# A transformer stack with six tiles in flight, shifts and value blocks moved by DMA, and a new order on every engine

## What was changed

A round now spans six tiles: the finish of T, the feed-forward of T+1, the attention of T+2, the k projection, values and transposes of T+3, the entry and q projection of T+4, and the row shift of T+5. The shifts of both layers are transfers from SBUF to SBUF, on SyncE's queue. The values of a tile are two products of 128 rows; ten transfers lay the rows out in windows. One of the two rotary additions goes to GpSimd. The tables are scaled once for each layer, and the loop is unrolled by eight rounds. Every engine's list has a new order. The core of the diff (what is left out: the semaphore names, the unchanged bodies in the new form with an offset, the weight loads):

```diff
+        def rounds(e, first, one_round):
+
+            for T in range(first, 0):
+                one_round(T, T % TPB, None)
+            with e.Fori(0, DEPTH) as L:
+                with e.Fori(0, BATCH - 1) as b:
+                    for r in range(TPB):
+                        one_round((L * BATCH + b) * TPB + r, r, None)
+                for r in range(TPB):
+                    one_round((L * BATCH + (BATCH - 1)) * TPB + r, r, L)
+
+        quads = lambda t: t.rearrange("p (j t) -> p j t", t=P)
+        row = lambda t: H[:, t, :].rearrange("p a d -> p (a d)")
...
+            def enter(off):
+
+                t, s = T + off, (r + off) % 2
+                if isinstance(T, int):
+                    wait(e, "v_ready", 2 * t)
+                wait(e, "gelu_ready", 3 * t - 6)
+                wait(e, "in_shifted%d" % s, parity_count(IN_DMAS, t, s))
+                e.sem_inc(S["pe_step"], 1)
+                e.transpose(PS_MIX[1][:, 3 * P:], SHIFTED_IN[s][:, :], IDENT[:, :]).then_inc(S["xsT_ps"], 1)
...
+            def values(off, h):
+
+                t, s = T + off, (r + off) % 2
+                if h == 0:
+                    if not isinstance(T, int):
+                        e.wait_ge(S["h_ready"], t - 1)
+                else:
+                    wait(e, "hm_ready", t - 1)
+                e.sem_inc(S["pe_step"], 1)
+                e.matmul(PS_MIX[h][:, :], TILE_T[s][:, :], Wqkv[:, 2 * INNER + 512 * h:2 * INNER + 512 * h + 512],
+                         start=True, stop=True).then_inc(S["v_ps"], 1)
...
+            deep = lambda off: not isinstance(T, int) or T + off >= 0
+            if deep(2):
+                scores(2)
+            if deep(3):
+                project(3, 1)
+                values(3, 0)
+                values(3, 1)
+            if deep(2):
+                p_transposes(2, 0)
+                p_transposes(2, 1)
+            if deep(1):
+                xn_transpose(1)
+            if deep(2):
+                pv(2, 0)
+                pv(2, 1)
+            if deep(3):
+                qk_transposes(3, 0, 0)
+            if deep(1):
+                ff_up(1)
+            if deep(3):
+                qk_transposes(3, 0, 1)
+            enter(4)
+            if deep(2):
+                o_transposes(2)
+            project(4, 0)
+            if deep(2):
+                out_project(2)
+            if deep(3):
+                qk_transposes(3, 1, 0)
+                qk_transposes(3, 1, 1)
+                masks(3)
+            if deep(1):
+                ff_down(1)
...
+            def copy_v(off, h):
+
+                t, s = T + off, (r + off) % 2
+                if h == 0 and (not isinstance(t, int) or t >= 1):
+                    wait(e, "v_spread%d" % (1 - s), parity_count(V_DMAS, t - 1, 1 - s))
+                wait(e, "v_ps", 2 * t + (h + 1))
+                e.activation(V_ROWS[s][:, h, :], PS_MIX[h][:, :], ACT.Copy).then_inc(S["v_ready"], 1)
...
+            deep = lambda off: not isinstance(T, int) or T + off >= 0
+            if deep(2):
+                exps(2)
+            if deep(3):
+                copy_v(3, 0)
+            if deep(2):
+                copy_p(2, 0)
+                copy_p(2, 1)
+            if deep(3):
+                square(3, 1)
+                copy_v(3, 1)
+            if deep(1):
+                gates(1)
+            if deep(3):
+                keys_before(3)
+                copy_qk(3, 0, 0)
+            leave_first(4)
+            if deep(2):
+                copy_o(2, 0)
+            if deep(3):
+                copy_qk(3, 0, 1)
+            if deep(2):
+                copy_o(2, 1)
+            square(4, 0)
+            if deep(3):
+                copy_qk(3, 1, 0)
+                copy_qk(3, 1, 1)
...
+            def residual(off):
+
+                t, s = T + off, (r + off) % 2
+                wait(e, "wo_ps", t + 1)
+                e.tensor_tensor(MID[s][:, 0:2, :].rearrange("p k d -> p (k d)"), row(h_tile(T, off)), PS_MIX[1][:, 0:P],
+                                ALU.add).then_inc(S["hm_ready"], 1)
+
+            def stats(off):
+
+                t, s = T + off, (r + off) % 2
+                wait(e, "mid_shifted%d" % s, parity_count(MID_DMAS, t, s))
+                e.bn_stats(STATS[:, :], MID[s][:, 0:3:2, :])
...
+            deep = lambda off: not isinstance(T, int) or T + off >= 0
+            if deep(0):
+                finish(0)
+            if deep(2):
+                row_max(2)
+            if deep(1):
+                stats(1)
+            if deep(3):
+                normed(3, 0)
+            if deep(1):
+                xn(1)
+            if deep(2):
+                row_sum(2)
+            if deep(1):
+                xn_affine(1)
+            if deep(2):
+                sum_inverse()
+            if deep(3):
+                square_sums(3, 1)
+            if deep(2):
+                att_out(2)
+            if deep(3):
+                new_tables(3, 1)
+                turn_sin(3, 1)
+                turn_cos(3, 1).then_inc(S["turned"], 1)
+                add_turned(1)
+                normed(3, 1)
+            if deep(1):
+                hidden(1)
+            square_sums(4, 0)
+            if deep(2):
+                residual(2)
+            new_tables(4, 0)
+            turn_cos(4, 0)
+            turn_sin(4, 0).then_inc(S["turned"], 1)
...
+            def add_turned(off, i):
+
+                t = T + off
+                wait(e, "turned", 2 * t + (i + 1))
+                e.sem_inc(S["pool_step"], 1)
+                e.tensor_tensor(TURN_COS[:, i, :], TURN_COS[:, i, :], TURN_SIN[:, i, :], ALU.add).then_inc(S["summed"], 1)
...
+            deep = lambda off: not isinstance(T, int) or T + off >= 0
+            if deep(3):
+                add_turned(3, 0)
+            if deep(1):
+                rstd(1)
+            if deep(3):
+                norms(3, 1)
+            norms(4, 0)
+
+        def sp_round(e, T, r, L):
+
+            def spread_v(off):
+
+                t, s = T + off, (r + off) % 2
+                wait(e, "v_ready", 2 * t + 2)
+                e.sem_inc(S["sp_step"], 1)
+                wait(e, "o_ps", t - 1)
+                e.sem_inc(S["sp_step"], 1)
+                for h in range(2):
+                    for w in range(1, NWIN):
+                        e.dma_start(V_WINDOWS[s][64 * h:64 * h + 64, w, :], V_ROWS[s][WIN * (w - 1):WIN * (w + 1), h, :])\
+                            .then_inc(S["v_spread%d" % s], 16)
+                    e.dma_start(V_WINDOWS[s][64 * h:64 * h + WIN, 0, :], V_ROWS[1 - s][P - WIN:, h, :]).then_inc(S["v_spread%d" % s], 16)
+                    e.dma_start(V_WINDOWS[s][64 * h + WIN:64 * h + 64, 0, :], V_ROWS[s][0:WIN, h, :]).then_inc(S["v_spread%d" % s], 16)
+
+            def shift_mid(off):
+
+                t, s = T + off, (r + off) % 2
+                wait(e, "hm_ready", t + 1)
+                e.sem_inc(S["sp_step"], 1)
+                e.dma_start(MID[s][1:P, 2, :], MID[s][0:P - 1, 1, :]).then_inc(S["mid_shifted%d" % s], 16)
+                edge = ZEROS[0:1, :] if (r + off) % TPB == 0 else MID[1 - s][P - 1:P, 1, :]
+                e.dma_start(MID[s][0:1, 2, :], edge).then_inc(S["mid_shifted%d" % s], 16)
+
+            def shift_in(off):
+
+                t, s = T + off, (r + off) % 2
+                wait(e, "xsT_ps", t + 1)
+                e.sem_inc(S["sp_step"], 1)
+                x = SHIFTED_IN[s]
+                here = h_tile(T, off)
+                e.dma_start(x[:, 0:64], row(here)[:, 0:64]).then_inc(S["in_shifted%d" % s], 16)
+                e.dma_start(x[1:P, 64:P], row(here)[0:P - 1, 64:P]).then_inc(S["in_shifted%d" % s], 16)
+                edge = ZEROS[0:1, :] if (r + off) % TPB == 0 else row(h_tile(T, off - 1))[P - 1:P, 64:P]
+                e.dma_start(x[0:1, 64:P], edge).then_inc(S["in_shifted%d" % s], 16)
...
+            if deep(3):
+                spread_v(3)
...
+            if deep(2):
+                shift_mid(2)
...
+            shift_in(5)
```

More of the change, by code:

```diff
@@ L854, in project @@
[L854 to L874, removed]
+        IN_DMAS, MID_DMAS, V_DMAS = 16 * 3, 16 * 2, 16 * 10
@@ L875, in qk, with scores @@
                 e.sem_inc(S["pe_step"], 1)
                 for h in range(2):
-                    e.matmul(PS_ATT[:, 512 * h:512 * h + 512], IDENT_BF[:, :], MASK[:, 0 if first_a else 1, :],
+                    e.matmul(PS_ATT[:, 512 * h:512 * h + 512], IDENT_BF[:, :], MASK[:, 0 if (r + off) % TPB == 0 else 1, :],
                              start=True, stop=False, skip_group_check=True)
+            def scores(off):
+                t, s = T + off, (r + off) % 2
+                wait(e, "qkT_ready", 4 * t + 4)
+                e.sem_inc(S["pe_step"], 1)
@@ L896, in values @@
[L896 to L909, removed]
@@ new lines, in p_transposes, with pv @@
+            def p_transposes(off, hb):
+                t = T + off
+                if hb == 0:
+                    wait(e, "p_ready", t + 1)
```

(161 more changed lines are left out.)

496 lines of the change are left out of this document (179 added, 317 removed).

## The program it belongs to

```python
def shift_tokens(t):                     # second half of the columns comes from the row before
    a, s = jnp.split(t, 2, -1)
    s = jnp.pad(s, ((0, 0), (1, 0), (0, 0)))[:, :-1]
    return jnp.concatenate([a, s], -1)

def attn_layer(x, Wqkv, qs, ksc, Wo):
    q, k, v = heads(x @ Wqkv)
    q, k = l2norm(q) * qs, l2norm(k) * ksc
    q = q * cos * scale + rotate_half(q) * sin * scale      # tables depend on the row
    k = k * cos / scale + rotate_half(k) * sin / scale
    # each window of 32 rows sees its own 32 rows and the 32 before it
    sim = where(mask, -max, einsum('bhwie,bhwje->bhwij', bq, look(bk)) * 8.0)
    out = einsum('bhwij,bhwje->bhwie', softmax(sim), look(bv))
    return merge_heads(out) @ Wo

def ffn_layer(x, g, bln, W1, b1, W2, b2):
    a, gate = jnp.split(layernorm(x) * g + bln @ W1 + b1, 2, -1)
    return a * gelu(gate) @ W2 + b2

for i in range(6):
    x = attn_layer(shift_tokens(x), ...) + x
    x = ffn_layer(shift_tokens(x), ...) + x
```

## The kernel as it stood

| | |
|---|---|
| median of 3 runs | 7307.99 us (7279.57 to 7327.39) |
| profiled execution: time, span | 7302.62 us, 7300.4 us |
| TensorE (PE) busy | 5692.2 us, 78% |
| VectorE (DVE) busy | 5513.6 us, 76% |
| ScalarE (ACT) busy | 3741.7 us, 51% |
| GpSimd (POOL) busy | 1739.7 us, 24% |
| granted TensorE clock, mean | 0.901 |
| first line of the chain that ended last | issue 38%; POOL 12%; DVE 10% |

### One profiled run, no edit

One profiled execution on the slowest core, in us unless ns is written; L12 is line 12 of the kernel. 1 busy time (PEld: TensorE's weight loads), 2 busy tenths in 40 slices (PEclk: granted clock), 3 DMA queues, 4 the chain that ended last, 5 costly groups with the idle time before them and its releaser, 6 DMA issues.

```text
span 7300.4 us, 194331 instructions
## 1 busy us (share of the span) xinstructions
PE 5692.2 (78%) x80213; PEld 3476.8 (48%) x80406; DVE 5513.6 (76%) x9202; ACT 3741.7 (51%) x6123; POOL 1739.7 (24%) x2158
## 2 busy tenths in 40 slices
PE   7755864775487458888888888888888888888888
PEld 2243133224313335555555555555555555555555
DVE  5574766567575668888888888888888888888888
ACT  3551462256146325555555555555555555555555
POOL 0040021004001222232232222322222223222232
PEclk7886786688678779999999999999999999999999
DMA  1000000000000000000000000000000000000000
GB/s 39 7 1 15 9 3 1 18 9 1 12 13 3 1 26 2 2 2 16 2 2 2 10 7 2 2 9 9 2 2 2 16 2 2 2 16 2 2 2 13
DMA packets 37576, 52.29 MB, mean 7 GB/s; under 512 B 9685, under 2 KB 23769, under 8 KB 36058
## 3 DMA queue, kind: packets, MB, share of 16 engines
q1 hardware_dynamic: 36954, 42.73, 2.1%
HBM read 34.31 MB, written 8.39 MB: 6 GB/s over the span
## 4 chain that ended last, share of the span: by engine, by line
issue 38%; POOL 12%; DVE 10%; POOLq 3%; DVEq 1%; PE 0%; ACT 0%; ACTq 0%
POOL b_INV_NORM L1211 12%; DVE b_UNIT_QK L1127 3%; DVE b_SQUARE_SUM L1099 3%; DVE b_ROW_SUM L1161 3%; POOLq L1210 2%; DVEq L1162 1%; POOLq L1292 0%; POOLq L843 0%; DVE b_SUM_INV L1163 0%; POOL b_RSTD L1215 0%; DVE b_H L1324 0%; PE b_PS_QK L863 0%; DVEq L1101 0%; DVE b_LN_STATS L1316 0%; POOL b_LN_RSTD L1288 0%
## 5 line engine op out<-in xcount | busy, mean ns | idle before, releaser
L1211 POOL TENSOR_TENSOR b_INV_NORM<-b_SQUARE_SUM,b_NHALF 128x16 f32<-128x16 f32 x388 | 1138.2, 2933 | 57.0
L1048 ACT ACTIVATE b_V_WINDOWS<-b_PS_MIX 128x512 f32<-128x512 f32 x776 | 439.3, 591 | 1048.8 <-PE b_PS_MIX L907 1048.8
L907 PE MATMUL b_PS_MIX<-b_Wqkv,b_TILE_T 128*64 128x512 f32 x3104 | 781.7, 624 | 111.4 <-DVE b_MID L1359 90.3
L608 DVE TENSOR_REDUCE a_MAX_HALF<-a_PS_MAX 128x1 f32<-128x512 f32 x1024 | 644.2, 684 | 261.5 <-PE a_PS_MAX L279 242.7
L483 ACT ACTIVATE a_PROBS_T<-a_PS_WIDE 128x1024 f32<-128x1024 f32 x512 | 512.4, 1026 | 569.5 <-PE a_PS_WIDE L301 567.0
L863 PE MATMUL b_PS_QK<-b_Wqkv,b_TILE_T 128*128 128x512 f32 x1556 | 758.6, 610 | 2.8 <-DVE b_TURN_SIN L1106 2.4
L1215 POOL TENSOR_TENSOR b_RSTD<-b_VAR_EPS,b_NHALF 128x1 f32<-128x1 f32 x192 | 105.7, 550 | 2385.7 <-DVE b_VAR_EPS L1141 2385.7
L1127 DVE TENSOR_TENSOR b_UNIT_QK<-b_TURN_COS,b_INV_NORM 128x1024 f32<-128x1024 f32 x388 | 475.6, 1226 | 262.5 <-POOL b_INV_NORM L1211 244.4
L279 PE MATMUL a_PS_MAX<-a_K_PACK,a_Q_PACK 64*128 64x512 bf16 x1024 | 434.2, 445 | 179.7 <-DVE a_MAX_HALF L608 162.9
L1040 ACT ACTIVATE b_SQUARES<-b_PS_QK 128x1024 f32<-128x1024 f32 x389 | 398.3, 1024 | 220.1 <-PE b_PS_QK L863 220.1
L1112 DVE TENSOR_TENSOR b_TURN_COS<-b_TURN_COS,b_TURN_SIN 128x1024 f32<-128x1024 f32 x389 | 476.7, 1225 | 35.9
(11 more groups left out here) (214 smaller groups left out, 11059.8 us busy)
## 6 DMA issues: line engine op xcount, KB each, us to landing
parts_dram<-a_QK_PARTS SPq DMA_DIRECT2D x24, 256.0 KB, 2.3
a_Q_PACK<-parts_dram SPq DMA_DIRECT2D x384, 16.0 KB
a_K_PACK<-parts_dram SPq DMA_DIRECT2D x384, 16.0 KB
b_Wqkv<-wqkv_dram SPq DMA_DIRECT2D x6, 1024.0 KB, 4.9
b_Wqkv<-wqkv_dram SPq DMA_DIRECT2D x6, 512.0 KB, 3.6
b_Wo<-wo_dram SPq DMA_DIRECT2D x6, 512.0 KB, 3.9
out_dram<-X SPq DMA_DIRECT2D x1, 2048.0 KB, 8.7
b_W_UP<-w_dram SPq DMA_DIRECT2D x6, 341.0 KB
```

Of the source, the lines that this page charges most:

```text
L608: e.tensor_reduce(MAX_HALF[:, a, qt, h:h + 1], PS_MAX[h][:, :], AX.X, ALU.max).then_inc(S["mx_red"], 1)
L907: x = e.matmul(PS_MIX[w % 2][64 * h:64 * h + 64, :], TILE_T[sf][:, WIN * w:WIN * w + SPAN], Wqkv[:, 2 * INNER + 512 * h:2 * INNER + 512 * ...
L1211: e.tensor_tensor(INV_NORM[:, i, :], SQUARE_SUM[:, i, :], NHALF[:, :], ALU.pow).then_inc(S["rn_ready"], 1)
```

## On the chip

Faster: a run takes 5.1% less time than it did.

| | before | after |
|---|---|---|
| median, of four runs each | 7309.02 us (7279.57 to 7327.39) | 6930.18 us (6919.46 to 6943.75) |
| profiled execution: span | 7300.4 us | 6938.4 us |
| ratio, 95% interval | | 0.9486 [0.9448, 0.9524] |

A forecast was written before the change was run, and what follows sets the result against it. VectorE was taken to bound the round alone: 18.2 us of work plus 2.5 idle make 20.7, 3.1 less; over 192 rounds 595 us, so 7,308 - 595 = about 6,710 us, range 6,500 to 6,980 with 8 chances in 10.

The forecast's parts named there:

- The work taken from VectorE: Transformer stack: one of two 1.225 us additions per round and the JOINED copies leave VectorE, 19.8 to about 18.2 us.
- VectorE bounds the round alone: Transformer stack: with TensorE down to some 17.5 us a round, VectorE at about 18.2 us alone sets its length.
- the halved products: TensorE's value products: two full ones instead of eight half-height ones, 4.0 us a round down to 1.9.
- VectorE's idle time: Transformer stack: VectorE's idle time per round falls from 4.0 us to 2.5.
- The two waits that the change aimed at: VectorE's waits for GpSimd's inverse norms (53.4 us) and the shifted rows (55.5 us), together 2.6 us a round.
- the three that were to stay: VectorE's waits for the scores, the exponential and the second squares, expected to remain within 2.5 us idle a round.
- the one buffer that the scores and the attention product share: PS_ATT carries a tile's scores, maximum, exponential, product and transposes in series, so VectorE would still wait.
- the 20.7 forecast: Forecast round of the stack: 18.2 us of VectorE work plus 2.5 idle, 3.1 us less than before.
- The forecast's old round of 23.8 us: Old round in the stack, from 42 rounds in 1,000 us: VectorE works 19.8 us and idles 4.0.
- The fifteen new transfers of a round: Claimed affordable: 4.4 us of queue issue a round, a megabyte landing in 4.9 us, each having most of a round.

## Afterwards

### Why the time was forecast well enough and its reasons only in part

**Main cause.** In the old order of three tiles VectorE waited for GpSimd and TensorE in every round; the new order takes most of these waits away, and some of the work. An undisturbed round (no end of a sequence in it, no halt of TensorE) of the old kernel lasts 22.8 us, of which VectorE works 19.5 and waits 2.5 (1.3 for GpSimd's norms, 1.2 for TensorE's output projection and row shift). Undisturbed in the new order it lasts 19.2 us, with 18.0 of work and 0.5 of waits. More than half of that gain is given back at once: TensorE runs dry of instructions, because the body of eight rounds is fetched anew and the fetches fall into its densest runs of small products. With a body of two rounds for three sequences of four, the same rounds took 6,506 us instead of 6,930.

The account: 192 rounds x (22.8 - 19.2) = 691 us gained. What the mean round has above the undisturbed one was 1.1 us before (23.9, mostly around the ends of sequences and layers), 211 us, and is 2.8 us now (22.0), 538 us. 691 + 211 - 538 = 364; measured 379.

**The work taken from VectorE** was forecast as 19.8 to 18.2 us a round and measured 18.1. But in the kernel as it is that alone is no gain clear of the noise: with the addition of 1.23 us put back on VectorE the new kernel took 6,929.95 us beside 6,930.18 (0.952 and 0.949 of the old kernel on their own chips), and its short rounds grew by 0.5 us.

**"VectorE bounds the round alone"** failed. It compared forecast busy times, 18.2 us for VectorE and 17.5 for TensorE. In the new kernel TensorE is busy for 18.4 us a round, and 17.4 with the body of two rounds, where its mean granted clock is 0.99 instead of 0.94. With 1.93 us of value products added to TensorE the new kernel took 7,114 us, 184 more (some 210 against the old kernel on its own chip), so the halved products, passed over in the forecast as off the bound, are worth about that. In the old order 1.3 us of the same work, the products of two of the four windows, were free: without them the old kernel took 7,303.9 us beside 7,307.2. Not all of it need be free there: the product of the first window stands ahead of the row shift that VectorE waits for, 0.5 us a round, and no run shortened it.

**VectorE's idle time**, forecast as 2.5 us a round, was the mis-sized term: 3.8 measured. The two waits that the change aimed at, for GpSimd's norms and for the shifted rows, did go, from 2.6 us a round to 0.1. Of the three that were to stay, two did: for the scores (66.4 us in 46 rounds) and for the second squares (22.9). For the exponential VectorE does not wait (0.0); it does for the attention product (27.2) and for the layernorm's power on GpSimd (19.9), which were not named. Nor is the one buffer that the scores and the attention product share the main cause: with two rounds to a body the buffer is the same, and the wait for the scores is 18.6 us in a millisecond. The idle time is then 1.7 us and the round 19.7, better than the 20.7 forecast. So two errors met: the order was better than forecast by 1.0 us or more, and the fetch, not thought of, cost some 2.2 us a round, 424 us (390 against the old kernel on its own chip). The forecast of 6,710 us was 220 us too low, and that its range held is luck in so far as the two offset each other. The forecast's old round of 23.8 us was also a mean that held 1.0 us or so of sequence ends; the undisturbed old round is 22.8.

**The fifteen new transfers of a round** were forecast to hide behind the other work, and they do. With the bytes of the ten value transfers cut from 1 MB to 20 KB a round the time was 6,913 us, 0.950 of the old kernel beside 0.949. The other five, the row shifts, were not varied; VectorE's statistics, which need two of them, never wait for them (0.0 us in 46 rounds), and no wait of TensorE for the other three shows. Nor do the transfers hold up the fetch: a block of instructions takes 1.07 us (median) beside them and 1.11 in the old kernel without them.

**What the fetch looks like.** The trace shows a block of 16 KB begun 0.5 us before TensorE halts, and the halt mostly ends 2.2 to 2.8 us after the beginning. Rounds without such a halt average 19.8 us, with one 21.6, with two 24.0. Scores and attention product are 128 products and 128 weight loads each, 256 instructions, which TensorE gets through in 1.7 us, less than the 2.2 to 2.8 us. The Trainium skill, "Runtime: NRT & Kernel Launch", section "Instruction fetch mechanics", says that instructions come in blocks of 16 KiB, 256 of them, that TensorE's instruction memory holds 128 KiB, and that crossing into a new block is mostly hidden. The block's size agrees with the trace (16,384 bytes), and so may the 128 KiB: two rounds, some 1,350 products and weight loads and the instructions around them (an estimated 94 KB, from 134 blocks in 45.5 rounds), went round almost without fetches. "Mostly hidden" does not agree here: 52 halts over 0.8 us in a millisecond, with 134 blocks. The same section takes the fetch stalls of branches as a reason for full unrolling; here the loop was the faster form by some 400 us.

**What stays open.** No run has the deeper order alone. Put back by themselves, the addition costs a short round 0.5 us and the old amount of value products 0.9, of the 3.6 us that an undisturbed round gained; how the rest divides among the depth, the new lists and the row shifts moved to transfers was not separated. Why the new order draws the blocks into the scores (22 of 79 begin there, 3 of 61 in the old kernel, 6 of 77 in the old kernel with its loop written out) was not tried. A round of the new kernel is close to three blocks of instructions (134 in 45.5 rounds), so the borders of the blocks would stay near the same places for several rounds; that is argued, not shown. That the place of the program decides is shown: the fourth sequence of a layer, the same program in both kernels, has a fourth and a fifth round of 21.4 to 24.7 us behind the body of eight rounds and of under 20 us behind the body of two. How much of the stall is the halt itself and how much the lower clock after it (120 us of a millisecond at 0.50, before 31, with two rounds to a body 27) was not separated either. With two rounds to a body the first tiles of a sequence were treated like the others in three sequences of four, and the other engines' bodies were shorter too, so the price of the fetch holds up to that.

### What to carry to other kernels

Look for gaps put down to "issue" inside a run of many small instructions, and set them beside the transfers of the instruction queue: a loop body that was written out to simplify edges can give back more than half of what the order that it carries gains. Take the round's length from its distribution, not from the mean: the short rounds tell what an order can do, the long ones what disturbs it. And before work is taken off an engine, ask by the chain of waits whether that engine ends last; in the old order 1.3 us less of TensorE, cut off its path, were worth nothing, in the new one 1.9 us more cost about 1.0.

### What the runs showed of the hardware

The same power on 128 x 1 numbers on GpSimd takes longer in the records when it stands behind the long addition: 1,568 ns in the new kernel, 549 with the addition back on VectorE (the line below), 550 in the old kernel. The rows can't tell whether it runs longer or only ends later; in the new kernel VectorE waits for it 0.4 us a round.

```profile
...
L1346 POOL TENSOR_TENSOR b_RSTD<-b_VAR_EPS,b_NHALF 128x1 f32<-128x1 f32 x46 | 25.2, 549 | 211.4 <-DVE b_VAR_EPS L1260 211.4
...
```

The addition itself takes 2,346 ns on GpSimd and 1,226 on VectorE, 1.9 times as long. The Trainium skill, "GPSIMD Engine Reference", section "Performance versus the Vector engine", states 1.96 for an addition of twice the size; the trace agrees.
